# A weight chunk laid out by row half, expert and 64 columns, and ring loads with one row distance

### What does this kernel compute?

```python
def ffn(hidden, gW1, gb1, gW2, gb2, eW1, eb1, eW2, eb2):      # hidden (16, 112, 256)
    x = transpose(hidden, (1, 0, 2))
    h = relu(einsum('bsh,oh->bso', x, gW1) + gb1)
    g = (einsum('bsh,eh->bse', h, gW2) + gb2).mean(axis=1)   # (112, 8): a gate of each position
    W1 = einsum('be,eoi->boi', g, eW1)                       # eW1 (8, 1024, 256)
    b1 = g @ eb1
    W2 = einsum('be,eoi->boi', g, eW2)                       # eW2 (8, 256, 1024)
    b2 = g @ eb2
    y = relu(einsum('bsi,boi->bso', x, W1) + b1[:, None, :])
    y = einsum('bsi,boi->bso', y, W2) + b2[:, None, :]
    return transpose(y, (1, 0, 2))

x = x + attention(layernorm(x), ctx)
x = x + ffn(layernorm(x), ...)
```

### What was edited?

The tile of the natural chunk gets the form (row half t, expert e, 64 columns) where it had (expert, 128 columns). After the transposes the partitions of `w_split`, and so the rows of `split_dram`, are ordered (t, e, 8 rows) where they were (e, t, 8 rows). A ring load then addresses its 16 rows as `r`, one distance apart, where it addressed them as two nested dimensions (t of 2, e of 8). The natural loads take 64 columns (256 bytes) at a time where they took 128; a first-layer chunk still has two loads, now one for each row half where it was one for each half of the experts, and a second-layer chunk has four where it had two. The semaphore's target counts these loads.

```diff
-        w_nat = lasting.take("w_nat", [P, E, P], F32)
+        w_nat = lasting.take("w_nat", [P, 2, E, P // 2], F32)
...
+        OUTS_UPTO = [sum(kind == "out" for kind, _, _ in ORDER[:m]) for m in range(CHUNKS + 1)]
...
                 kind, i, a = ORDER[m]
-                for part in range(2):
+                for t in range(2):
+                    cols = slice(P // 2 * t, P // 2 * t + P // 2)
                     if kind == "in":
-                        src = w1.rearrange("(e s) p k n -> p e s k n", s=2)[:, 4 * part:4 * part + 4, i // 4, a,
+                        src = w1.rearrange("(e s) p k n -> p e s k n", s=2)[:, :, i // 4, a,
                                                                            P * (i % 4):P * (i % 4) + P]
-                        dst = w_nat[:, 4 * part:4 * part + 4]
-                    else:
-                        src = w2.rearrange("(e c) p k n -> p e c k n", c=OT // 2)[:, :, i // 2, i % 2, :]
-                        src = src.rearrange("p e (j n) -> p e j n", j=2)[:, :, part, P * a:P * a + P]
-                        dst = w_nat[:].rearrange("p (e j) n -> p e j n", j=2)[:, :, part]
-                    sp.dma_start(dst, src).then_inc(nat_loaded, 16)
+                        sp.dma_start(w_nat[:, t], src[:, :, cols]).then_inc(nat_loaded, 16)
+                        continue
+                    src = w2.rearrange("(e c) p k n -> p e c k n", c=OT // 2)[:, :, i // 2, i % 2, :]
+                    for part in range(2):
+                        half = src.rearrange("p e (j n) -> p e j n", j=2)[:, :, part, P * a:P * a + P]
+                        sp.dma_start(w_nat[:, t].rearrange("p (e j) n -> p e j n", j=2)[:, :, part],
+                                     half[:, :, cols]).then_inc(nat_loaded, 16)
...
                     for n, piece in enumerate((0, 0, 0, 1, 1, 2)):
-                        src = split_dram[m, piece].rearrange("(e t k) f -> t e k f", e=E, t=2)
+                        src = split_dram[m, piece].rearrange("(r k) f -> r k f", r=2 * E)
                         sp.dma_start(ring[n:P:SLOTS, 32 * part:32 * part + 32, :].rearrange("p s i -> p (s i)"),
-                                     src[:, :, 4 * part:4 * part + 4, :]).then_inc(ring_loaded[part], 16)
+                                     src[:, 4 * part:4 * part + 4, :]).then_inc(ring_loaded[part], 16)
...
-                    pe.wait_ge(nat_loaded, 32 * (m + 1))
+                    pe.wait_ge(nat_loaded, 16 * (2 * (m + 1) + 2 * OUTS_UPTO[m + 1]))
...
-                                        w_nat[:].rearrange("p e (o q) -> p (e o) q", q=8)[:, :, q], ident[:])
+                                        w_nat[:].rearrange("p t e (o q) -> p (t e o) q", q=8)[:, :, q], ident[:])
```

### What does the profiler show before the change?

One profiled execution on the slowest core, in us unless ns is written; L12 is line 12 of the kernel. 1 busy time (PEld: TensorE's weight loads), 2 busy tenths in 40 slices (PEclk: granted clock), 3 DMA queues, 4 the chain that ended last, 5 costly groups with the idle time before them and its releaser, 6 DMA issues.

```text
span 1454.7 us, 35712 instructions
## 1 busy us (share of the span) xinstructions
PE 836.4 (57%) x15107; PEld 669.6 (46%) x15107; DVE 548.5 (38%) x803; ACT 500.2 (34%) x781; POOL 404.9 (28%) x510
## 2 busy tenths in 40 slices
PE   4889999984444544555445554445554555454554
PEld 4667777753233433444334444334433444343443
DVE  7666766741222322233223333223332233232242
ACT  3557767552131322233222233222322322322221
POOL 6435545433121322131122113211211221232010
PEclk9999999996566776667767777766776667766677
DMA  4686766602522222222222222222222222222112
GB/s 136 178 200 154 174 175 159 155 27 75 106 91 85 86 92 85 85 92 86 85 104 85 86 86 85 92 86 87 90 105 85 85 85 86 84 90 81 73 55 55
DMA packets 89255, 145.95 MB, mean 100 GB/s; under 512 B 13482, under 2 KB 66842, under 8 KB 82850
## 3 DMA queue, kind: packets, MB, share of 16 engines
q1 hardware_dynamic: 89122, 144.00, 31.6%
HBM read 102.78 MB, written 41.03 MB: 99 GB/s over the span
## 4 chain that ended last, share of the span: by engine, by line
DMA 55%; PE 24%; SPq 10%; DVE 4%; POOL 3%; issue 2%; ACT 0%; POOLq 0%; ACTq 0%
DMA ring<-split_dram 47%; PE banks L1751 10%; SPq L672 6%; PE banks L1726 6%; DMA k_stack<-k_dram 5%; PE banks L314 3%; PE banks L1424 2%; PE banks L1465 2%; DMA split_dram<-w_split 2%; SPq L528 2%; PE banks L1447 1%; DMA y<-xmid_dram 1%; SPq L656 1%; SPq L535 1%; SPq L689 1%
## 5 line engine op out<-in xcount | busy, mean ns | idle before, releaser
L1304 DVE COPY wb<-banks 128x896 f32<-128x896 f32 x231 | 251.9, 1091 | 730.6 <-PE banks L1726 730.3
L1084 ACT ACTIVATE wb<-banks 128x896 f32<-128x896 f32 x281 | 255.0, 917 | 770.5 <-PE banks L1726 770.4
L1726 PE MATMUL banks<-spread,ring 64*128 64x112 bf16 x4096 | 193.1, 253 | 518.7 <-DMA ring<-split_dram 518.7
L1726 PEld LDWEIGHTS banks<-spread,ring 64*128 64x128 bf16 x4096 | 144.4, 116 | 585.7 <-issue 582.9
L829 POOL CAST w_split<-w_rest 128x1024 bf16<-128x1024 f32 x32 | 33.2, 1036 | 652.4 <-ACT w_rest L964 618.8
L1751 PE MATMUL banks<-wb,ht 128*32 128x128 f32 x3584 | 158.5, 335 | 0.2 <-issue 0.2
L1751 PE MATMUL banks<-wb,xt 128*32 128x128 f32 x3584 | 151.7, 324 | 1.0
L1174 DVE TENSOR_REDUCE maxima<-banks 112x2 f32<-112x750 f32 x128 | 117.8, 935 | 32.7 <-PE banks L1424 30.0
L1751 PEld LDWEIGHTS banks<-wb,ht 128*32 128x32 f32 x3584 | 118.6, 134 | 18.9 <-issue 9.4
L1751 PEld LDWEIGHTS banks<-wb,xt 128*32 128x32 f32 x3584 | 113.9, 130 | 20.1 <-issue 6.1
L890 ACT ACTIVATE probs<-banks 128x448 f32<-128x448 f32 x192 | 100.7, 544 | 30.7 <-PE banks L1447 28.6
(11 more groups left out here) (131 smaller groups left out, 963.4 us busy)
## 6 DMA issues: line engine op xcount, KB each, us to landing
ring<-split_dram SPq DMA_DIRECT2D x384, 128.0 KB
split_dram<-w_split SPq DMA_DIRECT2D x32, 768.0 KB, 16.3
w_nat<-in_w SPq DMA_DIRECT2D x64, 256.0 KB, 14.1
k_dram<-k_parts SPq DMA_DIRECT2D x16, 576.0 KB, 3.4
k_stack<-k_dram SPq DMA_DIRECT2D x32, 288.0 KB
k_stack<-k_dram SPq DMA_DIRECT2D x32, 192.0 KB
c_raw<-in_ctx_t SPq DMA_DIRECT2D x16, 375.0 KB, 5.2
k_stack<-k_dram SPq DMA_DIRECT2D x32, 96.0 KB
```

What stands on the lines that cost most here:

```text
L1084: act.activation(outputs_of(n, q), formed(bank), ACT.Copy).then_inc(form_act, 1)
L1304: dve.tensor_copy(outputs_of(n, q), formed(bank))\
L1726: last = pe.matmul(banks[:, form_bank(half) + t, NQ * r:NQ * r + NQ], ring[rows, 4 * q + r, :], spread[rows], start=True, stop=True)
```

### What were the times without the change?

| | |
|---|---|
| time, median of three runs | 1455.75 us |
| the profiled execution's own time | 1456.46 us |
| its span | 1454.7 us |
| TensorE matmul busy | 836.4 us (57%) |
| VectorE busy | 548.5 us (38%) |
| ScalarE busy | 500.2 us (34%) |
| GpSimd busy | 404.9 us (28%) |
| DMA, mean over the span | 100 GB/s, 145.95 MB in 89255 packets |
| share of DMA in the chain that ended last | 55%, of it ring<-split_dram 47% |
| forms, line 1726: busy, and idle just before them | 193.1 us, 518.7 us |
| w_nat<-in_w: issues, KB each, median to landing | 64, 256.0 KB, 14.1 us |
| split_dram<-w_split: issues, KB each, median to landing | 32, 768.0 KB, 16.3 us |
| ring<-split_dram: issues, KB each | 384, 128.0 KB |

### What was predicted before the run?

It took the second stage as bound by a 33.5 us loop of one DMA transfer (ring loads on two engines) and TensorE; 33.5 to 18.5 is 15 us, times 31 chunks 465 us, plus some 5 us: about 985 us, range 915 to 1110.

### What happened to the run time?

Change in run time: -39.4%.

The changed kernel takes 883.32 us (median of four runs, 880.50 to 885.71) against 1456.41 us, a ratio of 0.606 with a 95% interval of 0.6037 to 0.6083.

A forecast was written before the change was run, and what follows sets the result against it.

The forecast's parts named there:

- the ring wait leaves the loop: Second stage: ring loads on all 16 engines land in 3 to 5 us, removing some 19 us from the loop.
- The forecast's worst case: Ring loads stay on two engines, doubled natural packets cost up to 1 us per chunk: 1485 us; slower had chance 0.04.
- the new pace of a chunk: Second stage: each chunk falls to 18.5 us, saving 15 us times 31 chunks, 465 us.
- The old pace: Second stage before the change: the loop of DMA transfer and TensorE work closes after 33.5 us.
- a chain of other engines: Second stage: transposes, copies, GpSimd's split, store issue, ring issues and landing take over at about 18 us per chunk.
- TensorE's own work: Second stage: TensorE's busy time of 16.3 us per chunk lies close below the next chain.
- a rising clock: Second stage: TensorE's 16.3 us would be less if its clock rises from 0.69; no size given.
- The opening: Start of the kernel, outside the 31 counted chunks: some 5 us gained.
- the natural loads with twice the packets cost little: Natural loads: halved pieces, twice the packets, lie three chunks ahead and cost little.

### Why the kernel became faster, and why the forecast was too slow

In what follows, a half of the ring is six loads of 128 KB, "forms" are the matmuls of TensorE that read the ring, "values" those that use what the forms made, and a period is the time of one chunk.

**The main cause is that the ring loads went from two DMA engines to sixteen.** With that a half of the ring landed 2.8 to 3.6 us after its last issue where it had taken 23, and TensorE's idle time in the feed-forward stage fell from 15.9 to 2.0 us a chunk (50% of 32.1 us, 13% of 15.1 us). Before, while ring loads alone were in flight, the DMA share was 0.12 at 52 GB/s, two engines of sixteen, and nearly all the time just two of their 8 KB packets were in flight. With the new natural layout kept but the 16 rows split by a gap into 2 times 8, the share was 0.12 at 50 GB/s and the kernel took 1517.9 us; with 4 times 4 rows 0.25 at 103 GB/s and 1051.8 us. With the old natural layout kept but each load issued as two calls of eight rows, it took 960.68 us, against 1456.78 for the kernel before timed beside these runs. The layout of the natural chunk is what lets 16 rows lie at one distance; by itself it gains nothing, as the 1517.9 us show.

The Trainium skill, "DMA: Bandwidth & Descriptors", section "Why a DMA increments its semaphore by 16 and not by 1", states that a DMA issued from SyncE takes the largest number of engines up to 16 that divides the slowest dimension of both its patterns, and that each engine used ends with a descriptor of its own for the semaphore. The runs agree: shares of 0.12 and 0.25 for outer sizes 2 and 4, and counts of 4-byte packets whose differences fit 2, 4, 8 and 16 such descriptors a call exactly.

**The step "the ring wait leaves the loop" was right.** The forecast had a half of the ring landing 3 to 5 us after its issue; in the changed kernel it was 2.8 to 3.6 us where it had been 23. The forecast's worst case, that the loads stay on two engines and the smaller natural pieces cost 1 us a chunk (1485 us), is the run with 2 times 8 rows, at 1517.9 us, about 2 us a chunk above the kernel before; the second store call is in that number too, and no row or run shows the 1 us.

**The step that failed is the new pace of a chunk, 18.5 us in the forecast.** It was 15.1 us (484.2 us for 32 chunks), and this makes up most of the miss: 544 us gained there, over 32 chunks, against 465 us over 31. (The old pace, put at 33.5 us from two chunks, was 32.1 us over the stage, which works the other way.) Of the forecast's 18.5 us, TensorE's 16.3 us of work leave 2.2 us of waiting; the measured 15.1 us are 13.1 us of work and 2.0 us of waiting. So nearly all of the difference is work that went faster. That the waiting came out close is luck: the forecast let a chain of other engines close once a chunk, and that would have held the pace at 18 us however fast TensorE was. Two terms were mis-sized.

The first is that chain: a chunk's transposes and their copies, GpSimd's split, the store of the split, and the ring load that SyncE issues behind this store, in all 18 us. Its length was right, its closing was not. In the changed kernel a set of transposes began at 580.17 us, and the ring half issued behind its store landed at 597.37 us, 17.2 us later. But the next transposes stand in TensorE's order ahead of the wait for that half, so they ran while it was on its way (start us, us):

```profile
580.17 1.16 PE L1585 MATMUL banks<-ident,w_nat 128*128 128x128 f32 x8
...
593.02 1.16 PE L1585 MATMUL banks<-ident,w_nat 128*128 128x128 f32 x8
597.50 0.57 PE L1729 MATMUL banks<-spread,ring 64*128 64x112 bf16 x16 [3.33 <-DMA ring<-split_dram]
```

The first operation of four splits on GpSimd, and the last of the first one (start us, us):

```profile
582.86 1.04 POOL L832 CAST w_split<-w_rest 128x1024 bf16<-128x1024 f32 x1 [9.62 <-ACT w_rest L967]
587.29 2.15 POOL L838 TENSOR_TENSOR w_split<-w_rest,w_split 128x1024 bf16<-128x1024 f32 x1
595.70 1.04 POOL L832 CAST w_split<-w_rest 128x1024 bf16<-128x1024 f32 x1 [6.26 <-ACT w_rest L967]
...
614.74 1.04 POOL L832 CAST w_split<-w_rest 128x1024 bf16<-128x1024 f32 x1 [4.31 <-ACT w_rest L967]
627.60 1.04 POOL L832 CAST w_split<-w_rest 128x1024 bf16<-128x1024 f32 x1 [6.27 <-ACT w_rest L967]
```

The second split starts at 595.70 us, 1.7 us before the half lands. So a period in which TensorE waits for the ring is followed early by the next chunk's split: the distances between splits are 12.8, 19.0 and 12.9 us, so a late landing is largely made good in the next period. What a chain costs is the part of it that lies between one start of its first step and the next, not its length. With the first ring half issued ahead of the store, which takes the split out of that half's way, the kernel took 834.98 us: the chain had still cost 48 us of 883 us, 1.5 us a chunk. The waits of the forms for the ring fell by 35 us with it and TensorE's busy time by 15 us.

The second is TensorE's own work, below which no chunk can fall. The forecast took it as 16.3 us a chunk, as measured at a mean granted clock of 0.69. With most of the DMA waits gone, the same work takes 13.1 us a chunk (391.35 us busy in 450 us, which is 29.8 chunks of 15.1 us) at a mean of 0.95. These are means over stretches at 2.4 GHz and others at 1.2 GHz. In the changed kernel's chain (start us, us, what), 16 forms take 0.93 us right after a wait for the ring, where the granted clock is 0.50, and 0.50 us later in the same unbroken run of matmuls, where it is 1.00:

```profile
567.75 0.93 PE banks L1729 x16
...
572.19 0.50 PE banks L1729 x16
```

The forecast named a rising clock and left it out of its sum. The granted clock of the feed-forward stage was 0.70 with the rows as 2 times 8 (1517.9 us), 0.84 as 4 times 4 (1051.8 us), 0.90 with two calls a load (960.68 us), 0.95 in the changed kernel and 1.00 with the ring's first half ahead of the store: the less TensorE waited, the faster it was in between. So removing waits gave back more than the waits: over the whole kernel the idle time before the forms fell by 465 us (518.7 to 54.1), and the busy time of the same 15,107 matmuls by another 109 us (836.4 to 727.5).

**The opening was the smaller miss:** 5 us were forecast and 30.9 us came before the first values. SyncE had stood there at the transfers behind the first ring loads. Its issues of a natural load and of the first load of `y` (the input of the feed-forward stage) in the chain, before and then after (start us, us):

```profile
341.52 12.68 SPq L656
354.31 8.82 SPq L689
```

```profile
339.33 1.46 SPq L653
...
341.53 1.33 SPq L692
```

These two calls took 21.5 us before and 2.8 us after.

The forecast's step that the natural loads with twice the packets cost little was right for the changed kernel: they land 3.1 and 4.1 us after their issue (medians of the two kinds) where it was 14.1 us, and no wait for them stands among the costly ones. With the ring on two engines it may not hold: with 2 times 8 rows the kernel took 61 us more than the kernel before, but the store's second call is in that number too.

### What carries over to other kernels?

Where a transfer lands far later than its bytes explain, read the DMA share in a stretch where it alone is in flight: here shares of 2/16 and 4/16 showed that its pattern, not the memory, set its rate, and the remedy was an outermost dimension that divides over all engines, on both sides, even though the natural loads went in smaller pieces for it. When a stall falls away, price the next limit by the engine's busy time at the clock that it is granted in stretches without the stall, and count of the next chain only what repeats between two starts of its first step.

### What did the runs show of the hardware that was not expected?

A backlog of ring loads on two of sixteen engines held up SyncE at the transfers behind them, which have 128 outer rows: a store of 768 KB took a median of 8.89 us to issue before the change and 0.37 us after it, and two natural loads 8.96 us before and 1.86 us (twice the pieces) after; with the ring rows at 2 times 8 again, one natural load took 17.49 us to issue. So in this kernel the narrow transfers cost the issue time of the wide ones behind them in the same program order; what in the queue holds the issue is not shown. A call itself is dearer on more engines, but little: a ring load's issue took a median of 0.49 us on two engines, 0.505 us on four and 0.589 us on sixteen.
